# A fused two-FFN attention layer: three PSUM banks for the max scores and two for the dense work, and five scheduled steps moved

## What was changed

The ring of the dense work shrinks from three banks to two, the max scores get three banks instead of two, and exp keeps its two under a name. The step numbers of `xT2`, `kT` with its split, `qT` with its split, `oCopy` and `xT3` with its split are moved by one or two.

```diff
--- before.py
+++ after.py
@@ -28,7 +28,9 @@
 EPS = 1e-5
 W_SCALE = 1.0 / 127.0
 Q_SCALE = float(D) ** -0.5
-N_DENSE = 3
+N_DENSE = 2
+N_MAX = 3
+N_EXP = 2
 N_RES = 4
 
 
@@ -42,17 +44,17 @@
     ("gate1", 2, -65), ("silu1", 2, -65), ("up1", 2, -65), ("hid1", 2, -64),
     ("down1", 0, -63), ("down1", 1, -63), ("down1", 2, -61), ("down1", 3, -61), ("ffn1", 0, -60),
     ("stats2", 0, -60), ("stats2", 1, -59), ("aggr2", 0, -58), ("norm2", 0, -58), ("res", 0, -57),
-    ("xT2", 0, -54), ("qkv", 0, -53), ("qkv", 1, -53), ("qkv", 2, -51), ("qkv", 3, -51),
+    ("xT2", 0, -55), ("qkv", 0, -53), ("qkv", 1, -53), ("qkv", 2, -51), ("qkv", 3, -51),
     ("rope", 0, -47), ("rope", 1, -46), ("rope", 2, -45), ("rope", 3, -43),
-    ("kT", 0, -40), ("kSplit", 0, -40), ("qT", 0, -38), ("qSplit", 0, -38),
+    ("kT", 0, -42), ("kSplit", 0, -42), ("qT", 0, -40), ("qSplit", 0, -40),
     ("place", 0, -32), ("vAug", 0, -31),
     ("neg", 0, -5), ("maxT", 0, -4), ("rows", 0, -4),
     ("neg", 1, 11), ("maxT", 1, 12), ("rows", 1, 12),
-    ("oCopy", 0, 17), ("oT", 0, 18), ("oDiv", 0, 19),
-    ("oCopy", 1, 33), ("oT", 1, 34), ("oDiv", 1, 35),
+    ("oCopy", 0, 16), ("oT", 0, 18), ("oDiv", 0, 19),
+    ("oCopy", 1, 32), ("oT", 1, 34), ("oDiv", 1, 35),
     ("attnT", 0, 37), ("proj", 0, 39), ("attnAdd", 0, 40),
     ("stats3", 0, 40), ("stats3", 1, 41), ("aggr3", 0, 41), ("norm3", 0, 42),
-    ("xT3", 0, 46), ("split3", 0, 46),
+    ("xT3", 0, 47), ("split3", 0, 47),
     ("gate2", 0, 49), ("silu2", 0, 49), ("up2", 0, 49), ("hid2", 0, 50),
     ("gate2", 1, 51), ("silu2", 1, 51), ("up2", 1, 51), ("hid2", 1, 52),
     ("gate2", 2, 53), ("silu2", 2, 53), ("up2", 2, 53), ("hid2", 2, 54),
@@ -167,8 +169,8 @@
         attn = [sb(f"attn{k}", [P, T, C]) for k in range(2)]
         attnT = sb("attnT", [P, L])
 
-        max_ps = [ps(f"max_ps{k}") for k in range(2)]
-        exp_ps = [ps(f"exp_ps{k}") for k in range(2)]
+        max_ps = [ps(f"max_ps{k}") for k in range(N_MAX)]
+        exp_ps = [ps(f"exp_ps{k}") for k in range(N_EXP)]
         pv_ps = ps("pv_ps")
         dense_ps = [ps(f"dense_ps{k}") for k in range(N_DENSE)]
 
@@ -433,7 +435,7 @@
 
                         wait(act, pv_done, n // 4 - T + 1)
                     act.wait_ge(expscore_ready, n + 1)
-                    nc.scalar.activation(probs[:, t, hs, :], exp_ps[n % 2][:], ACT.Exp).then_inc(exp_done, 1)
+                    nc.scalar.activation(probs[:, t, hs, :], exp_ps[n % N_EXP][:], ACT.Exp).then_inc(exp_done, 1)
                 elif what in ("xT1", "xT3", "kT", "qT"):
                     k = what[-1] if what[0] == "x" else what[0]
                     wait_dense(act, st)
@@ -492,7 +494,7 @@
                     half, v = divmod(x % PAIR_TILES, 4 * T)
                     t, hs = divmod(v, 4)
                     dve.wait_ge(maxscore_ready, m + 1)
-                    nc.vector.tensor_reduce(neg_max[x // PAIR_TILES][:, t, 4 * half + hs:4 * half + hs + 1], max_ps[m % 2][:],
+                    nc.vector.tensor_reduce(neg_max[x // PAIR_TILES][:, t, 4 * half + hs:4 * half + hs + 1], max_ps[m % N_MAX][:],
                                             AX_X, ALU.max, negate=True).then_inc(max_done, 1)
                 elif what == "neg":
                     m = neg_max[x][:]
@@ -601,8 +603,8 @@
                     t, hs = divmod(i, 4)
                     if i == 0 and g % 2 == 0:
                         pe.wait_ge(maxrows_placed[g // 2], 32 * (b + 1))
-                    wait(pe, exp_done, n - 1)
-                    nc.tensor.matmul(exp_ps[n % 2][:], operand["k"][b % 2][head_strip(hs), g, tile(t)],
+                    wait(pe, exp_done, n - N_EXP + 1)
+                    nc.tensor.matmul(exp_ps[n % N_EXP][:], operand["k"][b % 2][head_strip(hs), g, tile(t)],
                                      operand["q"][b % 2][head_strip(hs), g, :],
                                      start=True, stop=True).then_inc(expscore_ready, 1)
                 elif what == "max":
@@ -613,8 +615,8 @@
                         pe.wait_ge(ones_placed, 16 * 2)
                     if i == 0:
                         pe.wait_ge(placed[g], 16 * PLACE_DMAS * (b + 1))
-                    wait(pe, max_done, m - 1)
-                    nc.tensor.matmul(max_ps[m % 2][:], operand["q"][b % 2][head_strip(hs), g, tile(t)],
+                    wait(pe, max_done, m - N_MAX + 1)
+                    nc.tensor.matmul(max_ps[m % N_MAX][:], operand["q"][b % 2][head_strip(hs), g, tile(t)],
                                      operand["k"][b % 2][head_strip(hs), g, :],
                                      start=True, stop=True).then_inc(maxscore_ready, 1)
                 elif what == "maxT":
```

## The computation

```python
def ffn(x, w_gate, w_up, w_down):            # int weights of (384, 128), (384, 128), (128, 384), times 1/127
    gate = jnp.einsum('bsd,hd->bsh', x, wg)
    up = jnp.einsum('bsd,hd->bsh', x, wu)
    return jnp.einsum('bsh,dh->bsd', jax.nn.silu(gate) * up, wd)

def attn(x, qkv_w, qkv_b, proj_w, proj_b):   # H, D = 16, 8
    qkv = (x @ qkv_w.T + qkv_b).reshape(B, L, 3, H, D).transpose(2, 0, 3, 1, 4)
    q, k, v = qkv[0], qkv[1], qkv[2]
    q, k = apply_rotary(q, cos, sin), apply_rotary(k, cos, sin)
    a = jax.nn.softmax(jnp.einsum('bhqd,bhkd->bhqk', q, k) * D ** -0.5, axis=-1)
    out = jnp.einsum('bhqk,bhkd->bhqd', a, v)
    return out.transpose(0, 2, 1, 3).reshape(B, L, C) @ proj_w.T + proj_b

x = x + 0.5 * ffn(layernorm(x), w_gate, w_up, w_down)
x = x + attn(layernorm(x), qkv_w, qkv_b, proj_w, proj_b)
x = x + 0.5 * ffn(layernorm(x), w_gate, w_up, w_down)
```

## Baseline

| | before |
|---|---|
| time, median of 3 runs (lowest to highest) | 1228.73 us (1223.38 to 1230.73) |
| profiled execution: time, span | 1232.21 us, 1230.3 us |
| TensorE busy (PE) | 1094.4 us, 89% |
| VectorE busy (DVE) | 892.8 us, 73% |
| ScalarE busy (ACT) | 723.2 us, 59% |
| GpSimd busy (POOL) | 550.8 us, 45% |
| mean granted TensorE clock | 0.922 |

### Its profile

One profiled execution on the slowest core, in us unless ns is written; L12 is line 12 of the kernel. 1 busy time (PEld: TensorE's weight loads), 2 busy tenths in 40 slices (PEclk: granted clock), 3 DMA queues, 4 the chain that ended last, 5 costly groups with the idle time before them and its releaser, 6 DMA issues. The chain is left out here.

```text
span 1230.3 us, 18327 instructions
## 1 busy us (share of the span) xinstructions
PE 1094.4 (89%) x6349; PEld 533.6 (43%) x6349; DVE 892.8 (73%) x1812; ACT 723.2 (59%) x1351; POOL 550.8 (45%) x599
## 2 busy tenths in 40 slices
PE   4268989999999999999999999999999999899894
PEld 3134434454545444444444453544444444334333
DVE  2047668787888788887978887878888788776412
ACT  1011566667676666657666766666676767655550
POOL 5754344536464445555463645445554526120202
PEclk9676779999999999999999998999999999987886
DMA  2020102020111102020202011020202020200000
GB/s 54 13 63 14 42 10 55 11 55 20 40 34 29 46 11 57 16 55 11 64 11 54 21 42 32 21 54 11 54 20 55 3 64 3 54 11 11 2 9 9
DMA packets 27323, 38.12 MB, mean 31 GB/s; under 512 B 8096, under 2 KB 9760, under 8 KB 27232
## 3 DMA queue, kind: packets, MB, share of 16 engines
q1 hardware_dynamic: 27232, 36.96, 11.5%
HBM read 5.34 MB, written 4.19 MB: 8 GB/s over the span
## 5 line engine op out<-in xcount | busy, mean ns | idle before, releaser
L495 DVE TENSOR_REDUCE neg_max<-max_ps 128x1 f32<-128x512 f32 x1024 | 656.6, 683 | 195.6 <-PE max_ps L617 193.4
L436 ACT ACTIVATE probs<-exp_ps 128x512 f32<-128x512 f32 x1024 | 559.1, 595 | 269.1 <-PE exp_ps L605 264.1
L617 PE MATMUL max_ps<-k_op,q_op 32*128 32x512 f32 x1024 | 365.2, 521 | 23.6 <-DVE neg_max L495 16.4
L605 PE MATMUL exp_ps<-q_op,k_op 32*128 32x512 f32 x1024 | 320.9, 515 | 32.6 <-ACT probs L436 32.6
L633 PE MATMUL pv_ps<-probs,v_aug 128*32 128x512 f32 x2048 | 289.9, 640 | 3.8 <-ACT oT L463 2.7
L605 PEld LDWEIGHTS exp_ps<-q_op,k_op 32*128 32x128 f32 x1024 | 127.9, 188 | 279.9 <-ACT probs L436 192.9
L349 POOL TENSOR_SCALAR var_eps<-mean_var 128x4 f32<-128x4 f32 x48 | 11.2, 234 | 367.6 <-DVE mean_var L548 367.4
L617 PEld LDWEIGHTS max_ps<-k_op,q_op 32*128 32x128 f32 x1024 | 141.4, 190 | 75.5 <-DVE neg_max L495 66.4
L522 DVE SCALAR_TENSOR_TENSOR silu<-tanh,dense_ps 128x512 f32<-128x512 f32 x96 | 65.9, 686 | 84.9 <-ACT tanh L469 84.2
L660 PE MATMUL dense_ps<-w_downT,hid 128*128 128x128 f32 x768 | 101.0, 282 | 10.3 <-DVE hid L529 10.3
L660 PEld LDWEIGHTS dense_ps<-w_downT,hid 128*128 128x128 f32 x768 | 90.3, 191 | 26.8 <-issue 26.8
(11 more groups left out here) (99 smaller groups left out, 1137.8 us busy)
## 6 DMA issues: line engine op xcount, KB each, us to landing
q_op<-q_hi SPq DMA_DIRECT2D x128, 64.0 KB
k_op<-k_hi SPq DMA_DIRECT2D x128, 64.0 KB
x_in<-L_attn_x SPq DMA_DIRECT2D x16, 256.0 KB, 2.7
q_op<-q_lo SPq DMA_DIRECT2D x64, 64.0 KB
k_op<-k_lo SPq DMA_DIRECT2D x64, 64.0 KB
out<-y_out SPq DMA_DIRECT2D x16, 256.0 KB, 2.0
q_op<-zeros SPq DMA_DIRECT2D x64, 16.0 KB
q_op<-max_rows SPq DMA_DIRECT2D x64, 16.0 KB
```

The costliest lines, as they stand in the source:

```text
L436: nc.scalar.activation(probs[:, t, hs, :], exp_ps[n % 2][:], ACT.Exp).then_inc(exp_done, 1)
L495: nc.vector.tensor_reduce(neg_max[x // PAIR_TILES][:, t, 4 * half + hs:4 * half + hs + 1], max_ps[m % 2][:], AX_X, ALU.max, negate=True).t ...
L605: nc.tensor.matmul(exp_ps[n % 2][:], operand["k"][b % 2][head_strip(hs), g, tile(t)], operand["q"][b % 2][head_strip(hs), g, :], start=Tru ...
L617: nc.tensor.matmul(max_ps[m % 2][:], operand["q"][b % 2][head_strip(hs), g, tile(t)], operand["k"][b % 2][head_strip(hs), g, :], start=Tru ...
```

## A guess before measuring

TensorE's strictly in-order program was taken to set the pace. From 1228.7 us, minus 24 for the third max bank, plus 30 for up 1 and 11 for kT, gave about 1246 us, named as 1250 us, range 1227 to 1276 us.

## Timing with the edit

Run time went up by 3.2%.

| | before | after |
|---|---|---|
| time, median (lowest to highest) | 1228.92 us (1223.38 to 1230.73) | 1267.68 us (1263.82 to 1269.01) |
| ratio to before, 95% interval | | 1.0318, 1.0278 to 1.0358 |
| profiled span | 1230.3 us | 1265.7 us |

A forecast was written before the change was run, and what follows sets the result against it.

The forecast's parts named there:

- The step on up 1: Step 19, second FFN: with two dense banks TensorE waits for oDiv's division, net 1.9 us a batch, 30 us lost in all.
- drained queues: Behind the wait for the division in step 19: queues that have drained give back some 0.5 us a batch.
- The third max bank: Max matmuls waiting behind the VectorE reduction: at most some 3.2 us a batch, taken as 1.5 us, 24 us gained in all.
- kT's wait: Step 22: kT, moved there, waits 1.0 us for the rotary sum from GpSimd; 0.7 us counted, 11 us lost in all.
- The other moves: The earlier oCopy and the remaining moved steps, xT2 among them: taken as costing nothing.
- The strongest way to the other side: Bank gives back 3.2 us a batch, kT waits in slack: 1228.7 - 51 + 30, about 1208 us; faster by over 1%: chance 0.13.

## Review

### Why the forecast had the direction and fell short of the size

**The main cause.** The changed kernel took 1267.68 us against 1228.92 us, ratio 1.0318, because with two dense banks up 1 (the second up projection of the second FFN) takes the bank that the transposed attention output holds, and the division that reads that bank stands in the same step, behind the silu of gate 1. TensorE, whose program is in order, stood still for 2.20 us in every batch. With the division moved one step earlier, and nothing else changed, the kernel took 1206.46 us (0.9791): the wait was gone, and with it some 65 us by the ratios to before (61 us by the medians as they stand). The same move on the kernel before, with its three dense banks, gave 0.9976, nothing that can be told from noise. So without this one wait the change would have been a gain of 2%.

**The step on up 1 was right in its mechanism and too small in its size.** The prediction counted 2.4 us a batch of standing still, 0.5 us of it given back by drained queues, 30 us in all. The wait measured 2.20 us, and nothing of it was given back: without it a batch at full granted clock takes 65.2 us, 2.3 us less than the 67.5 us worked out for the changed kernel (0.3 us of this may be the move's own, which shortened a batch of the kernel before by that much). The rest of what the twelve full batches lost goes with the clock. Behind the wait the granted clock fell to 0.50, 1.2 GHz: the eight matmuls of the product with v took 1.94 us there and 1.06 us at full clock. Over these twelve batches the mean granted clock was 0.95 with the wait and 0.98 without it. Of the 51.1 us that these batches lost, the wait at full clock makes 28 us and the slower clock the other 23 us; a further 11 us lie ahead of these batches and behind them and were not split. The prediction had no term for the clock. The Trainium skill, "TensorE: Matmul & The Clock Gate", section "What's actually happening", says that the throttled state is the default and activity releases it; the granted clock of 0.50 right behind the wait fits that sentence, which does not tell why the clock stayed at 1.00 behind the same wait in other kernels of this case.

**The third max bank was under-sized.** The prediction took 24 us, from the 29.5 us in 600 us that the max matmuls' weight loads stood idle behind the reduction, with a batch of about 65 us; before, a batch took 66.8 us in the mean and 66.0 us at full clock. With the third bank taken away in the kernel whose up 1 does not wait, the time rose by some 37 us (0.9791 to 1.0089), by 28 us in the two profiled executions. About half of that, 15 us, lies in the twelve full batches, 0.8 us of each at full clock and the rest with the clock. The other 13 us lie ahead of the first finished batch and behind the twelve; the prediction had spread a batch's gain evenly and not looked there.

**kT's wait was there and was not the price it was taken for.** The prediction put 11 us on the 1.0 us that kT, the transpose of the keys, waits for the rotary sum. In the changed kernel kT waited 1.3 us a batch. But with the five steps moved and the banks left as they were, kT waited 1.1 us, xT2 (the transpose that feeds qkv) 1.3 us and gate 0 for its split input 0.5 us a batch, and the kernel was not slower at all (0.9954, batch at full clock 65.5 us against 66.0 us before). There those waits in part took the place of others: TensorE's waits for the score tiles' banks fell from 16.4 to 2.5 us in 600 us. With two dense banks kT's move was not taken back alone, but with the four moves other than xT2's (kT's among them) the kernel took 1248.43 us (1.0138), and with none of the five moves 1246.47 us (1.0126): no price for kT can be seen there either, though the latter kernel has a wait of 1.0 us a batch, of the queries' transpose, that the former has not.

**The other moves were taken as nothing, and xT2's was not nothing.** xT2, one step earlier, came 2.1 us too early for the normalized rows from GpSimd. Put back alone in the changed kernel it gave 1248.43 us (1.0138), some 22 us. Only 0.5 us a batch of this is the wait: the batch at full clock went from about 67.5 us (worked out, since no batch there ran at full clock throughout) to 67.0 us. The larger part is clock: with both waits in a batch, half clock followed up 1's wait 13 times out of 13; with xT2 back, the same 2.20 us wait was followed by it 2 times out of 13. xT2's wait is not needed for it, though: with the banks changed and no step moved, where xT2 does not wait, it followed 6 times out of 13. So the moved steps and the ring cost more together than apart: steps alone -0.5% (-0.2% with all runs counted), banks alone +1.3%, both +3.2%.

**The sum.** 24 us gained against 41 us lost gave 1246 us, named as 1250 us. The terms that the runs support are larger on both sides: about 28 to 37 us gained by the bank and 65 us lost by up 1's wait; the ring of two and the moved steps without that wait and without the third bank add 0.9%, some 11 us (1236.92 us, 1.0089). The prediction's direction rests on a cause that the runs confirm; its nearness to the measured time is helped by two errors that partly cancel, which is luck. The strongest way to the other side that it named, a full gain of the bank with kT's wait in slack, 1208 us, still held the 30 us of up 1; that the kernel without up 1's wait takes 1206.46 us meets its number and not its terms.

**What stays open.** Why the clock fell behind one wait and not behind another of the same length was not settled. The counts of 13, 2 and 6 out of 13 are from one profiled execution of each kernel; that the move of xT2 matters is shown by putting it back, not by what means. Half clock also came in 7 of the first 11 full batches of the kernel before, whose waits there were at most 0.8 us, so a long wait is not its only cause. The split of up 1's price into 28 and 23 us rests on that worked-out 67.5 us; with the banks changed and no step moved, which has the same wait of up 1, one batch at full clock was measured, at 67.6 us.

### What to carry to other kernels

When a ring of buffers is made smaller, write down who holds each buffer one ring length earlier, and look for a reader that stands in the same step as the new taker, behind other work on its engine: one such pair cost here more than the freed bank gave, and one step number settled it. An idle time in the list of waits has a price only after the clock and the slack are looked at: three waits of 2.9 us a batch together cost nothing in one kernel, and one of 2.2 us cost twice its length in another. Compare whole batches of equal granted clock first, and price the clock apart.

### What the runs showed of the hardware

A standstill of TensorE of 2.1 to 2.2 us can be followed by a stretch of several microseconds at a granted clock of 0.50 in a kernel that otherwise runs at 1.00; one such stretch adds 1.2 to 1.3 us to a batch (66.02 to 67.28 us before, 65.20 to 66.46 us with the division earlier). It does not follow each time: behind up 1's wait it came 13 times of 13 in the changed kernel, 2 times of 13 with xT2 put back, and 6 times of 13 with the banks alone changed. Nor does it need so long a standstill: it came in 7 of the first 11 full batches of the kernel before, in which TensorE's longest wait was 0.8 us.
